# Decoder layer with scan, attention and experts: the last feature's row folded out of the expert weights, and the bias put in its place

## The chip, the core and the metric

The kernel runs on one core of a Trainium2 chip. The metric is the device time of the program in microseconds. The core's engines work from queues of their own and wait for each other at semaphores: TensorE (PE in the rows; PEld its weight loads), VectorE (DVE), ScalarE (ACT), GpSimd (POOL) and SyncE (SP), which issues most DMAs.

## What is computed

The layer takes `x` of 4 x 256 tokens by 256 features and a context of 4 x 256 x 128. It runs attention with 16 heads over a selection of tokens, then a selective scan over the context gated by the result, then eight experts with a top-2 router. Each part ends with a residual sum and a layer norm.

```python
def _layernorm(x, axis=-1, eps=1e-05):
    m = jnp.mean(x, axis=axis, keepdims=True)
    v = jnp.var(x, axis=axis, keepdims=True)
    return (x - m) / jnp.sqrt(v + eps)
...
x = _layernorm(x + attention(x), axis=-1)
x = _layernorm(x + scan(ctx_1024, x), axis=-1)
x = _layernorm(x + experts(x), axis=-1)
...
# experts(x)
router_logits = jnp.einsum('bsh,he->bse', x, router_w) + router_b
...
expert_out = jax.nn.gelu(jnp.einsum('bsh,ehd->ebsd', x, expert_w) + expert_b[:, None, None, :])
combined = jnp.einsum('bse,ebsd->bsd', gates, expert_out)
return jnp.einsum('bsd,df->bsf', combined, out_w) + out_b
```

The experts read the output of the second layer norm. It has no scale or shift, so its 256 features add up to zero, and the last one is minus the sum of the others.

## The kernel before

The 1024 tokens are eight tiles of 128 (`t`, `un`), two to a batch `b`. After loads, input projections and the choice of attended tokens come 16 rounds `r`, written out by hand in the same order for every engine. A round holds four units of the scan (64 in all; unit `i` is half `j` of step `i // 2`, with 512 columns). ScalarE makes the decays (`exp_unit(i)`, two activations, line 738) into a ring of three PSUM banks; GpSimd the inputs (`products`, 1369); VectorE scans (`scan`, 1082) and multiplies by C (`times_c`, 1091); GpSimd adds pairs (`add_pair`, 1379); TensorE adds up the states in bank 0 (`sum_paired`, 397). `exp_unit(i)` waits for the product of unit `i - 3`. `scan(i)` waits for `exp_unit(i)`.

Attention for tile `r - 2` is threaded through the rounds from 2 on: `scores` (406) on TensorE, the maximum `score_max` (1098) on VectorE, its transpose `max_turn` (414), its negative `mTn` on ScalarE (913), `shift` (419), the exponential `Pm` (922), `probs_turn` (426), the copy `PT` (949), and in the round behind `mix_values` (437), `normalise`, `out_turn` (443), `OT` (868) and `out_proj` (449). `scores` of the next tile waits for the `PT` copy of this one. In round 0 ScalarE also spreads the keys (`block_keys`, four parts, line 835), and TensorE computes `values` (511 and 512).

From round 9 on the experts run. `expert_pair(t, q)` computes two experts for a tile, in full precision from parts: every weight and every activation is split into a high part of reduced mantissa (`ew_hi`, `x2h`) and the rest (`ew_lo`, `x2l`). A pair is seven products of 128 x 512: one of `ones2r` with `ho_eb` (571), whose two rows at partitions 64 and 96 hold the two parts of the bias, then high x high (573), high x low (574), twice, and low x high (580), twice. GELU (889) empties the bank; VectorE (1222) or TensorE (593) mixes with the gates; `mixed_turn` (613), `OT` (897) and `mixed_proj` (621) finish a tile. `BANKS` names the PSUM bank of each pair, and a pair waits for the GELU of the last that used it.

`x2_turn`, `x2_high` (879) and `x2_low` (1169) make a batch's parts, and `router(b)` (545) eight small products for the gates. After the last round, tiles 6 and 7 run with nothing beside them but their own mixes; VectorE does all four pairs of a tile there, and the last GELU comes in halves (976). Bank `X` (`psS[:, 4, :]`) lies unused between the first projections and round 7.

## Time and profile before

| | |
|---|---|
| Three timed runs | 249.48, 249.50, 249.88 us; median 249.5 |
| The profiled execution | 245.05 us; span 243.2 us |
| TensorE busy | 211.3 us (87%), 1028 instructions |
| VectorE busy | 219.0 us (90%), 394 instructions |
| ScalarE busy | 158.4 us (65%), 293 instructions |
| GpSimd busy | 171.7 us (71%), 189 instructions |
| Scans | 64, of 1220 ns, started between 35.9 and 207.8 us |
| Mean granted TensorE clock | 0.974 |

The span runs from the first to the last instruction. Busy time is what the instructions took, and where several of TensorE's overlap, it is counted once. A group's mean duration for TensorE holds its latency, so the step from one start to the next says more. The clock is that which TensorE was granted, as a share of 2.4 GHz.

### The profile page before, as it was taken

What the parts mean: (1) busy time and instruction counts of PE and PEld (TensorE: products, weight loads), DVE (VectorE), ACT (ScalarE), POOL (GpSimd) and SP (SyncE); (2) the same over time, 40 slices, a digit from 0 to 9 for tenths busy, and PEclk for the clock granted to TensorE, in tenths of its full rate; (3) what the DMA queues carried; (4) which work ended last, traced back from release to release, by engine and by line L of the source; (5) the groups of instructions that cost most, each with busy time, mean ns of one, the idle gap of its engine ahead of it and who ended that gap; (6) DMA issues with size and microseconds to landing.
All of it is one profiled execution on the core that took longest, in us unless ns stands there. A gap on an engine that the chain in (4) does not pass through costs nothing.

```text
span 243.2 us, 3420 instructions
## 1 busy us (share of the span) xinstructions
PE 211.3 (87%) x1028; PEld 159.2 (65%) x1028; DVE 219.0 (90%) x394; ACT 158.4 (65%) x293; POOL 171.7 (71%) x189
## 2 busy tenths in 40 slices
PE   8799899667889989787979989898797999989991
PEld 6233388334657757555758868687685888878861
DVE  5799999999989999999998999999997999866863
ACT  2896978837767657667564756886676687514530
POOL 4349159999989999949994998875999288413002
PEclk9999999899999999999976999999999999999998
DMA  7995762674733634325164224218050500000001
GB/s 242 380 398 183 161 141 80 154 138 129 143 121 85 125 90 134 97 76 121 53 96 81 72 100 136 39 45 129 23 153 3 126 26 19 3 0 24 22 1 43
DMA packets 21912, 25.49 MB, mean 105 GB/s; under 512 B 1715, under 2 KB 19635, under 8 KB 21764
## 3 DMA queue, kind: packets, MB, share of 16 engines
q1 hardware_dynamic: 20998, 23.57, 37.9%
q10 hardware_dynamic: 896, 1.71, 1.9%
q8 instruction: 8, 0.13, 0.2%
q14 instruction: 10, 0.08, 0.1%
HBM read 24.08 MB, written 1.20 MB: 104 GB/s over the span
## 4 chain that ended last, share of the span: by engine, by line
PE 26%; DVE 18%; ACT 7%; issue 5%; POOL 3%; POOLq 0%; DVEq 0%; ACTq 0%
DVE psS L1082 6%; PE psA L574 4%; PE psA L573 4%; PE psA L580 4%; DVE prods L1091 4%; PE psS L593 3%; PE psA L571 2%; PE psS L397 2%; ACT psS L738 2%; ACT L889 2%; PE psA L437 1%; PE psS L621 1%; POOL dBu L1369 1%; DVE mx L1098 1%; DVE s_wk L1222 1%
## 5 line engine op out<-in xcount | busy, mean ns | idle before, releaser
L1369 POOL TENSOR_TENSOR dBu<-Bb,du 128x512 f32<-128x512 f32 x64 | 80.3, 1276 | 20.1 <-DVE psS L1082 12.2
L1082 DVE TENSOR_TENSOR_SCAN psS<-psS,dBu 128x512 f32<-128x512 f32 x64 | 78.0, 1220 | 1.0 <-ACT psS L738 0.4
L738 ACT ACTIVATE psS<-delta,aneg 128x256 f32<-128x256 f32 x128 | 55.4, 470 | 18.3 <-DVE prods L1091 17.9
L1091 DVE TENSOR_TENSOR prods<-psS,Cb 128x512 f32<-128x512 f32 x64 | 42.9, 672 | 0.0
L1379 POOL TENSOR_TENSOR psm<-prods 128x512 f32<-128x512 f32 x31 | 40.3, 1300 | 1.6 <-DVE prods L1091 1.6
L397 PE MATMUL psS<-psm,s_pkC 128*128 128x256 f32 x124 | 34.1, 400 | 3.5 <-POOL psm L1379 3.5
L397 PEld LDWEIGHTS psS<-psm,s_pkC 128*128 128x128 f32 x124 | 23.4, 199 | 8.3 <-POOL psm L1379 4.5
L1344 POOL TENSOR_SCALAR ve<-mv 128x1 f32<-128x1 f32 (+1 forms) x20 | 4.3, 217 | 31.7 <-DVE mv L1113 20.5
L574 PE MATMUL psA<-ew_lo,x2h 128*128 128x512 f32 x60 | 23.8, 396 | 0.0
L573 PE MATMUL psA<-ew_hi,x2h 128*128 128x512 f32 x60 | 23.7, 394 | 0.0
L580 PE MATMUL psA<-ew_hi,x2l 128*128 128x512 f32 x58 | 18.2, 395 | 0.0
L437 PEld LDWEIGHTS psA<-Vbd,PT 104*128 104x128 f32 x128 | 16.5, 208 | 2.0 <-issue 2.0
L437 PE MATMUL psA<-Vbd,PT 104*128 104x102 f32 (+2 forms) x128 | 17.6, 296 | 0.0
L571 PE MATMUL psA<-ho_eb,ones2r 128*128 128x512 f32 x30 | 14.4, 481 | 3.4 <-ACT ge_more L889 2.7
L889 ACT ACTIVATE ge_more<-psA 128x512 f32<-128x512 f32 x14 | 7.9, 598 | 13.3 <-PE psA L580 12.2
L406 PE MATMUL psA<-bdK,QT 128*128 128x416 f32 x32 | 13.2, 536 | 1.2 <-ACT PT L949 1.1
L1345 POOL TENSOR_TENSOR rs<-ve,mhalf 128x1 f32<-128x1 f32 (+1 forms) x20 | 12.4, 622 | 1.9
L574 PEld LDWEIGHTS psA<-ew_lo,x2h 128*128 128x128 f32 x60 | 11.3, 188 | 2.7
L580 PEld LDWEIGHTS psA<-ew_hi,x2l 128*128 128x128 f32 x58 | 10.9, 188 | 2.7
L573 PEld LDWEIGHTS psA<-ew_hi,x2h 128*128 128x128 f32 x60 | 11.3, 189 | 1.6
L889 ACT ACTIVATE s_xT<-psA 128x512 f32<-128x512 f32 x15 | 8.3, 598 | 5.6 <-PE psA L580 5.5
L998 DVE SCALAR_TENSOR_TENSOR xc<-psS,cwh,xc 128x510 f32<-128x510 f32 (+5 forms) x9 | 8.3, 921 | 3.0 <-ACT xc L766 2.7
(204 smaller groups left out, 451.1 us busy)
## 6 DMA issues: line engine op xcount, KB each, us to landing
Bb<-bc_rows SPq DMA_DIRECT2D x16, 512.0 KB, 7.6
Cb<-bc_rows SPq DMA_DIRECT2D x16, 512.0 KB, 5.5
s_xT<-in_xT SPq DMA_DIRECT2D x2, 512.0 KB, 9.4
dBu<-in_ew SPq DMA_DIRECT2D x2, 512.0 KB, 10.9
s_x<-in_x SPq DMA_DIRECT2D x1, 1024.0 KB, 13.2
out<-th SPq DMA_DIRECT2D x8, 128.0 KB, 1.7
s_pkC<-in_pkC ACTq DMA_DIRECT2D x1, 577.5 KB, 5.6
prods<-in_ew SPq DMA_DIRECT2D x1, 512.0 KB, 7.1
```

Of the source, the lines that this page charges most:

```text
L397: mm = pe.matmul(Y[:, s % 2, :], ident, psm[:, s % 2, h * S:(h + 1) * S], start=False, stop=s % 8 >= 6 and h == 1, skip_group_check=True)
L437: mm = pe.matmul(psA[:, 2, 34 * j:34 * (j + w)], PT[:, j, :], Vbd[:, g:g + w, :, :], start=True, stop=True)
L571: pe.matmul(dst, ones2r[:, :], ho_eb[:, cols], start=True, stop=False)
L573: pe.matmul(dst, hi[:, t % 2, m, :], ew_hi[:, m, cols], start=False, stop=False)
L574: pe.matmul(dst, hi[:, t % 2, m, :], ew_lo[:, m, cols], start=False, stop=False)
L580: mm = pe.matmul(dst, lo[:, t % 2, m, :], ew_hi[:, m, cols], start=False, stop=m == HC - 1)
L738: ins = act.activation(ring(i)[:, h * S:(h + 1) * S], delta[:, e, b * S:(b + 1) * S], ACT.Exp, scale=aneg[:, n:n + 1])
L889: act.activation(ge[i % GE], expert_bank(i), ACT.Gelu_apprx_tanh).then_inc(ge_ok, 1)
L1082: dve.tensor_tensor_scan(ring(i), ring(i), dBu[:, s % 2, j * 512:(j + 1) * 512], 0.0, ALU.mult, ALU.add).then_inc(scan_ok, 1)
L1091: dve.tensor_tensor(prods[:, s % 2, j * 512:(j + 1) * 512], ring(i), Cb[:, r % 2, (i % 4) * 512 % TOK:(i % 4) * 512 % TOK + 512], ALU.mult ...
L1369: pool.tensor_tensor(dBu[:, e, cols].rearrange("p (h l) -> p h l", h=2), Bb[:, r % 2, cols].rearrange("p (h l) -> p h l", h=2), du[:, e, b ...
L1379: pool.tensor_tensor(psm[:, e, :], prods[:, e, 0:512], prods[:, e, 512:1024], ALU.add).then_inc(psm_ok[e], 1)
```

## The change

The change rewrites the experts' and the router's weights on the chip. Feature 255 is minus the sum of the others, so its weight row can be subtracted from all other rows and then left out. Its place (partition 127 of the second half, `m` = 1) is free: the activation there is set to a constant 64 and the weight row to the bias / 64. The seventh product of a pair goes, and with it `ones2r`.

The folding is done in nine parts, `k` = 0 for the router and 1 to 8 for blocks of 512 columns of the weights, all in bank `X`. `fold(k)` adds up high and low part with factors: `same_r` is the identity, `spread_r` takes row 127 off every row, `less_r` is the identity less its last entry's row, `sel_r` moves the bias into row 127. `fold_high(k)` on ScalarE copies the new high part; `left(k)` takes it off in the bank; `fold_low(k)` copies the rest as the new low part. The four factors lie in `x2h[1]`, unused till round 10, and are written ahead of `exp_unit(0)`.

`x2_high` and `x2_low` work on each half by itself, since the second has to write the constant. The copy of the bias rows (929) goes from round 3 to round 2, `sum_paired(16)` ahead of `max_turn` in round 9, and `router(2)` from the start of round 14 to the end of round 13.

```diff
-C_ID, C_WI, C_BQ, C_BI, C_M8, C_IOTA, C_TRI, C_VM, C_VD, C_TR8, C_ON2, C_END = np.cumsum(
-    [0, P, 2 * P, 2, 1, HPC, SLOTS, 2 * S, 2, 2, E * E, P]).tolist()
+C_ID, C_WI, C_BQ, C_BI, C_M8, C_IOTA, C_TRI, C_VM, C_VD, C_TR8, C_SEL, C_MARK, C_END = np.cumsum(
+    [0, P, 2 * P, 2, 1, HPC, SLOTS, 2 * S, 2, 2, E * E, P, 4]).tolist()
+UNIT = 64.0
+BLOCKS = 4
...
+        less_last, all_but_last, unit_last, floor = (c[:, C_MARK + i:C_MARK + i + 1] for i in range(4))
...
+        same_r, minus_r, spread_r, less_r = (x2h[1][:, i // 2, i % 2, :] for i in range(4))
...
+            def fold_router():
+                pe.wait_ge(turn_ok, 1)
+                pe.wait_ge(hi_ok, 1)
+                pe.wait_ge(lo_ok, 1)
+                for w in range(2):
+                    pe.matmul(X[:, 0:E], same_r, rw_both[:, 0, w, :], start=w == 0, stop=False, skip_group_check=True)
+                    pe.matmul(X[:, 0:E], spread_r, rw_both[:, 1, w, :], start=False, stop=w == 1, skip_group_check=True)
+                    mm = pe.matmul(X[:, E:2 * E], less_r, rw_both[:, 1, w, :], start=False, stop=w == 1, skip_group_check=True)
+                mm.then_inc(fold_mm, 1)
+            def left_router():
+                pe.wait_ge(foldh_ok, 1)
+                for m in range(HC):
+                    mm = pe.matmul(X[:, m * E:(m + 1) * E], minus_r, rw_hi[:, m, :], start=False, stop=True,
+                                   skip_group_check=True)
+                mm.then_inc(left_mm, 1)
+            def fold(k):
+                m, cb = (k - 1) // BLOCKS, (k - 1) % BLOCKS
+                cols = slice(cb * 512, (cb + 1) * 512)
+                pe.wait_ge(foldl_ok, k)
...
+                if m == 0:
+                    pe.matmul(X, same_r, ew_hi[:, 0, cols], start=True, stop=False)
+                    pe.matmul(X, same_r, ew_lo[:, 0, cols], start=False, stop=False)
+                    pe.matmul(X, spread_r, ew_hi[:, 1, cols], start=False, stop=False)
+                    mm = pe.matmul(X, spread_r, ew_lo[:, 1, cols], start=False, stop=True)
+                else:
+                    pe.matmul(X, less_r, ew_hi[:, 1, cols], start=True, stop=False)
+                    pe.matmul(X, less_r, ew_lo[:, 1, cols], start=False, stop=False)
+                    mm = pe.matmul(X, sel_r[:, :], ho_eb[:, cols], start=False, stop=True)
+                mm.then_inc(fold_mm, 1)
+            def left(k):
+                m, cb = (k - 1) // BLOCKS, (k - 1) % BLOCKS
+                pe.wait_ge(foldh_ok, k + 1)
+                pe.matmul(X, minus_r, ew_hi[:, m, cb * 512:(cb + 1) * 512], start=False, stop=True,
+                          skip_group_check=True).then_inc(left_mm, 1)
...
             skip_sum(0)
+            fold_router()
...
-                pe.matmul(dst, ones2r[:, :], ho_eb[:, cols], start=True, stop=False)
                 for m in range(HC):
-                    pe.matmul(dst, hi[:, t % 2, m, :], ew_hi[:, m, cols], start=False, stop=False)
+                    if q == 0:
+                        pe.wait_ge(x2h_ok, 2 * (t // 2) + m + 1)
+                    pe.matmul(dst, hi[:, t % 2, m, :], ew_hi[:, m, cols], start=m == 0, stop=False)
...
                     for b in range(B):
                         values(b)
+                    left_router()
+                    fold(1)
...
-                if r == 14:
-                    router(2)
                 if r >= 11:
                     expert_pair(r - 11, 3)
...
-                if r >= 1 and r != 9:
+                if r >= 1:
                     sum_paired(2 * r - 2)
+                if r == 1:
+                    left(1)
+                    fold(2)
+                if r == 2:
+                    fold(3)
                 if 0 <= first < NT:
                     max_turn(first)
...
                     mix_values(second)
+                if 2 <= r <= 6:
+                    left((3, 5, 6, 7, 8)[r - 2])
...
-                if r == 9:
-                    sum_paired(16)
...
                     probs_turn(first)
+                if r == 2:
+                    fold(4)
...
                     out_proj(second)
+                if r in (1, 2):
+                    left(2 * r)
+                if 2 <= r <= 5:
+                    fold(r + 3)
...
                     sum_paired(2 * r - 1)
+                if r == 13:
+                    router(2)
...
+            act.copy(same_r, ident)
+            act.mul(minus_r, ident, -1.0)
+            act.activation(spread_r, ident, ACT.Identity, scale=0.0, bias=less_last)
+            act.activation(less_r, ident, ACT.Identity, bias=less_last).then_inc(turn_ok, 1)
...
+            def fold_high(k):
+                act.wait_ge(fold_mm, k + 1)
+                o, src = folded(k, ew_hi, rw_hi)
+                act.copy(o, src).then_inc(foldh_ok, 1)
+            def fold_low(k):
+                act.wait_ge(left_mm, k + 1)
+                o, src = folded(k, ew_lo, rw_lo)
+                act.copy(o, src).then_inc(foldl_ok, 1)
...
-                act.copy(x2h[b % 2][:, :, :, :].rearrange("p q m t -> p (q m t)"), x2_bank(b)).then_inc(x2h_ok, 1)
+                src = x2_bank(b).rearrange("p (q m t) -> p q m t", q=2, m=HC)
+                act.copy(x2h[b % 2][:, :, 0, :], src[:, :, 0, :]).then_inc(x2h_ok, 1)
+                act.activation(x2h[b % 2][:, :, 1, :], src[:, :, 1, :], ACT.Identity, scale=all_but_last, bias=unit_last
+                               ).then_inc(x2h_ok, 1)
...
                     exp_unit(4 * r + 2)
+                if r == 0:
+                    fold_high(0)
...
+                    fold_high(1)
+                if r == 2:
+                    fold_low(2)
+                if 3 <= r <= 6:
+                    fold_high(r + 2)
...
+                if r == 2:
+                    fold_high(3)
...
+                if r == 1:
+                    fold_low(1)
+                if 2 <= r <= 6:
+                    fold_low((3, 5, 6, 7, 8)[r - 2])
-                if r == 3:
+                if r == 2:
                     act.wait_ge(eb_ld, 32)
                     act.copy(ho_eb[BIAS:P, :], eb_in[BIAS:P, :]).then_inc(eb_ok, 1)
...
                 if r == 0:
+                    fold_low(0)
                     block_keys(1)
+                if r in (1, 2):
+                    fold_high(2 * r)
...
+                if r == 2:
+                    fold_low(4)
...
+                dve.wait_ge(x2h_ok, 2 * b + 2)
+                dve.tensor_tensor(x2l[b % 2][:, :, 0, :], src[:, :, 0, :], x2h[b % 2][:, :, 0, :].bitcast(F32), ALU.subtract
                                   ).then_inc(x2l_ok, 1)
+                dve.scalar_tensor_tensor(x2l[b % 2][:, :, 1, :], src[:, :, 1, :], floor, x2h[b % 2][:, :, 1, :].bitcast(F32),
+                                         ALU.max, ALU.subtract).then_inc(x2l_ok, 1)
...
+    sel = np.zeros((P, P), np.float32)
+    sel[[BIAS, BIAS + 32], P - 1] = 1 / UNIT
+    last = (p == P - 1).astype(np.float32)
+    mark = np.stack([-last, 1 - last, UNIT * last, 2 * UNIT * last - UNIT], 1)
```

The order at three places follows, of before and of after apart. A name in a row is the tile written, then those read; what a row waits for stands in brackets.

ScalarE in round 0, before, from `exp_unit(3)` to `exp_unit(5)` (`bdK` is written by `block_keys`, `psS` by `exp_unit`):

```order
L738 ACTIVATE psS<-delta,aneg 128x256 [waits prod_ok]
L738 ACTIVATE psS<-delta,aneg 128x256
L835 ACTIVATE bdK<-psA,s_pkC 128x8x52 [waits kt_mm]
L835 ACTIVATE bdK<-psA,s_pkC 128x8x52
L738 ACTIVATE psS<-delta,aneg 128x256 [waits prod_ok]
L738 ACTIVATE psS<-delta,aneg 128x256
L835 ACTIVATE bdK<-psA,s_pkC 128x8x52 [waits kt_mm]
L835 ACTIVATE bdK<-psA,s_pkC 128x8x52
L738 ACTIVATE psS<-delta,aneg 128x256 [waits prod_ok]
L738 ACTIVATE psS<-delta,aneg 128x256
```

ScalarE at the same place, after:

```order
L915 CAST rw_both<-psS 128x2x8 [waits fold_mm]
L800 ACTIVATE psS<-delta,aneg 128x256 [waits prod_ok]
L800 ACTIVATE psS<-delta,aneg 128x256
L901 ACTIVATE bdK<-psA,s_pkC 128x8x52 [waits kt_mm]
L901 ACTIVATE bdK<-psA,s_pkC 128x8x52
L800 ACTIVATE psS<-delta,aneg 128x256 [waits prod_ok]
L800 ACTIVATE psS<-delta,aneg 128x256
L920 CAST rw_both<-psS 128x2x8 [waits left_mm]
L901 ACTIVATE bdK<-psA,s_pkC 128x8x52 [waits kt_mm]
L901 ACTIVATE bdK<-psA,s_pkC 128x8x52
L800 ACTIVATE psS<-delta,aneg 128x256 [waits prod_ok]
L800 ACTIVATE psS<-delta,aneg 128x256
```

Two copies of the router parts (`rw_both`) have come in, the second behind `exp_unit(4)` and ahead of `block_keys(1)` and `exp_unit(5)`; it waits for `left_mm`.

TensorE at the end of round 2, before, from `probs_turn(0)` to `scores(1)` (`psm` is a sum of the scan):

```order
L426 MATMUL psA<-s_pkC,Pm 104x128 [waits probs_ok]
L426 MATMUL psA<-s_pkC,Pm 104x128 x7
L397 MATMUL psS<-psm,s_pkC 128x256 [waits psm_ok1]
L397 MATMUL psS<-psm,s_pkC 128x256
L406 MATMUL psA<-bdK,QT 128x416 [waits pT_ok]
L406 MATMUL psA<-bdK,QT 128x416
```

TensorE there, after:

```order
L433 MATMUL psA<-s_pkC,Pm 104x128 x7
L488 MATMUL psS<-ew_hi,x2h 128x512 [waits foldl_ok]
L489 MATMUL psS<-ew_lo,x2h 128x512
L490 MATMUL psS<-ew_hi,x2h 128x512
L491 MATMUL psS<-ew_lo,x2h 128x512
L404 MATMUL psS<-psm,s_pkC 128x256 [waits psm_ok1]
L404 MATMUL psS<-psm,s_pkC 128x256
L502 MATMUL psS<-ew_hi,x2h 128x512 [waits foldh_ok]
L493 MATMUL psS<-ew_hi,x2h 128x512 [waits eb_ok,foldl_ok]
L494 MATMUL psS<-ew_lo,x2h 128x512
L495 MATMUL psS<-ho_eb,sel_r 128x512
L413 MATMUL psA<-bdK,QT 128x416 [waits pT_ok]
```

Between `probs_turn(0)` and the sum stands now `fold(4)`, and between the sum and `scores(1)` stand `left(4)` and `fold(5)`, with waits for ScalarE of their own.

TensorE at the end of round 13 and into round 14, before (`rw_both` is the router, `ew_hi` and `ew_lo` an expert pair):

```order
L397 MATMUL psS<-psm,s_pkC 128x256
L571 MATMUL psA<-ho_eb,ones2r 128x512 [waits ge_ok]
L573 MATMUL psA<-ew_hi,x2h 128x512
L574 MATMUL psA<-ew_lo,x2h 128x512
L573 MATMUL psA<-ew_hi,x2h 128x512
L574 MATMUL psA<-ew_lo,x2h 128x512
L580 MATMUL psA<-ew_hi,x2l 128x512 x2
L545 MATMUL psA<-rw_both,x2h 128x16 [waits x2l_ok]
L545 MATMUL psA<-rw_both,x2l 128x16
```

TensorE there, after:

```order
L404 MATMUL psS<-psm,s_pkC 128x256
L595 MATMUL psA<-rw_both,x2h 128x16 [waits x2l_ok]
L595 MATMUL psA<-rw_both,x2l 128x16
L595 MATMUL psA<-rw_both,x2h 128x16
L595 MATMUL psA<-rw_both,x2l 128x16
L595 MATMUL psA<-rw_both,x2h 128x16
L595 MATMUL psA<-rw_both,x2l 128x16
L595 MATMUL psA<-rw_both,x2h 128x16
L595 MATMUL psA<-rw_both,x2l 128x16
L620 MATMUL psA<-ew_hi,x2h 128x512 [waits ge_ok]
L621 MATMUL psA<-ew_lo,x2h 128x512
L620 MATMUL psA<-ew_hi,x2h 128x512
```

The router stood behind expert pair (3, 2) and stands ahead of it now, and the pair has no product of `ones2r`.

## Rows read from the trace of the kernel before

**Rows 1.** Table by stretch: start:end, length, busy us and instructions by engine, clock, DMA
```profile
core 0: us, PE busy (x) PEld busy (x) DVE busy (x) ACT busy (x) POOL busy (x), PEclk, DMA share, GB/s
35.00:60.00 25.00, 19.09 (x77) 13.44 (x77) 24.77 (x30) 18.37 (x42) 24.08 (x21) 0.93 0.58 131
60.00:110.00 50.00, 42.92 (x237) 31.86 (x235) 48.66 (x77) 34.64 (x70) 43.77 (x50) 1.00 0.42 106
...
172.00:215.00 43.00, 40.94 (x223) 35.25 (x224) 37.97 (x71) 28.47 (x52) 30.32 (x36) 1.00 0.20 50
...
47.00:60.00 13.00, 9.25 (x32) 5.46 (x32) 12.84 (x16) 7.24 (x16) 13.00 (x12) 0.89 0.66 144
124.00:132.00 8.00, 7.77 (x33) 6.98 (x34) 7.54 (x21) 3.61 (x8) 4.93 (x7) 0.57 0.79 120
```

**Rows 2.** Groups by shape: line, engine, operation, count, busy us, mean ns, idle before
```profile
L571 PE MATMUL psA<-ho_eb,ones2r 128*128 128x512 f32 x30 | 14.4, 481 | 3.4 <-ACT ge_more L889 2.7 <-ACT s_xT L889 0.6
...
L889 ACT ACTIVATE s_xT<-psA 128x512 f32<-128x512 f32 x15 | 8.3, 598 | 5.6 <-PE psA L580 5.5
```

**Rows 3.** Timeline of the tail: start, duration, engine, line, operation, count, idle and releaser
```profile
231.37 0.40 PE L571 MATMUL psA<-ho_eb,ones2r 128*128 128x512 f32 x1
...
231.61 0.39 PE L573 MATMUL psA<-ew_hi,x2h 128*128 128x512 f32 x1
...
231.84 0.40 PE L574 MATMUL psA<-ew_lo,x2h 128*128 128x512 f32 x1
...
232.63 1.00 DVE L1222 SCALAR_TENSOR_TENSOR s_wk<-ge_more,gates,s_wk 128x256 f32<-128x256 f32 x2 [1.08 <-ACT ge_more L889]
...
235.55 1.00 DVE L1222 SCALAR_TENSOR_TENSOR s_wk<-ge_more,gates,s_wk 128x256 f32<-128x256 f32 x2 [0.63 <-ACT ge_more L976]
```

**Rows 4.** Timeline around the third router
```profile
185.60 0.50 PE L571 MATMUL psA<-ho_eb,ones2r 128*128 128x512 f32 x1 [1.72 <-ACT ge_more L889]
...
187.37 0.26 PE L545 MATMUL psA<-rw_both,x2l 128*128 128x16 f32 x1
...
187.48 0.26 PE L545 MATMUL psA<-rw_both,x2h 128*128 128x16 f32 x1
...
188.34 0.17 DVE L1180 TENSOR_TENSOR lg<-psA,s_rb 128x16 f32<-128x16 f32 x1 [1.25 <-PE psA L545]
```

**Rows 5.** Timeline of round 0, with the table load ahead of it
```profile
32.29 1.28 ACT L738 ACT_TABLE_LOAD   x1 [1.69 <-DVE delta L1067]
...
41.45 1.10 ACT L835 ACTIVATE bdK<-psA,s_pkC 128x416 f32<-128x416 f32 x2
...
42.43 0.88 ACT L738 ACTIVATE psS<-delta,aneg 128x256 f32<-128x256 f32 x2
...
42.94 0.60 PE L512 MATMUL psA<-PT,th 104*104 104x256 f32 x2
...
43.38 1.03 PE L397 MATMUL psS<-psm,s_pkC 128*128 128x256 f32 x4
...
43.90 1.22 DVE L1082 TENSOR_TENSOR_SCAN psS<-psS,dBu 128x512 f32<-128x512 f32 x1
```

**Rows 6.** Timeline of rounds 2 to 6, maxima, scores and the bias copy, by engine
```profile
51.96 1.01 DVE L1098 TENSOR_REDUCE mx<-psA 128x16 f32<-128x832 f32 x1
...
60.01 1.02 DVE L1098 TENSOR_REDUCE mx<-psA 128x16 f32<-128x832 f32 x1 [0.17 <-PE psA L406]
...
69.93 1.02 DVE L1098 TENSOR_REDUCE mx<-psA 128x16 f32<-128x832 f32 x1 [0.84 <-PE psA L406]
...
79.23 1.01 DVE L1098 TENSOR_REDUCE mx<-psA 128x16 f32<-128x832 f32 x1
...
88.86 1.01 DVE L1098 TENSOR_REDUCE mx<-psA 128x16 f32<-128x832 f32 x1
...
58.31 1.66 PE L406 MATMUL psA<-bdK,QT 128*128 128x416 f32 x4 [1.11 <-ACT PT L949]
...
77.61 1.56 PE L406 MATMUL psA<-bdK,QT 128*128 128x416 f32 x4
...
64.06 1.90 ACT L929 CAST ho_eb<-ge_more 64x2048 fp32r<-64x2048 f32 x1
```

**Rows 7.** Timeline of round 10
```profile
133.88 0.42 DVE L1118 TENSOR_TENSOR th<-psA,s_x 128x256 f32<-128x256 f32 x1 [0.40 <-PE psA L449]
```

More of the change, by code:

```diff
@@ L114, in decoder_layer @@
         s_rb = sb("s_rb", [P, E])
[L115 to L116 removed]
+        sel = c[:, C_SEL:C_SEL + P]
+        sel_r = sb("sel_r", [P, P], F32R)
+        less_last, all_but_last, unit_last, floor = (c[:, C_MARK + i:C_MARK + i + 1] for i in range(4))
         ident = c[:, C_ID:C_ID + P]
@@ L220, in decoder_layer @@
         ew_ld = [sem(f"ld_ew{q}") for q in range(4)]
+        turn_ok, fold_mm, foldh_ok, left_mm, foldl_ok = (sem(n) for n in ("turn_ok", "fold_mm", "foldh_ok", "left_mm", "foldl_ok"))
         dve_step, pool_step, stored = sem("dve_step"), sem("pool_step"), sem("stored")
@@ L637, in _ @@
                 if r in (7, 13):
+                    if r == 7:
+                        pe.wait_ge(foldl_ok, 2 * BLOCKS + 1)
                     y_turns((r - 7) // 3)
@@ L753, in router_high @@
                 act.copy(rw_hi, s_rw[:, :, :])
-                act.copy(ones2r[:, :], ones2[:, :]).then_inc(hi_ok, 1)
+                act.copy(sel_r[:, :], sel).then_inc(hi_ok, 1)
             def copy_importance(n):
@@ L837, in block_keys, with folded @@
                 i.then_inc(bdk_ok, 1)
+            def folded(k, block, router):
+                if k == 0:
+                    return router, X[:, 0:HC * E].rearrange("p (m e) -> p m e", m=HC)
+                m, cb = (k - 1) // BLOCKS, (k - 1) % BLOCKS
+                return block[:, m, cb * 512:(cb + 1) * 512], X
+            def fold_high(k):
[6 more added lines that the diff above has]
+                act.copy(o, src).then_inc(foldl_ok, 1)
             def gate_exp(b):
@@ L1465, in constants @@
         headones[h, h // HPC, h % HPC] = 1
-    return np.eye(P, dtype=np.float32), mask8, iota, tri, own, own * weight[:, None], tri8, ones2, headones.reshape(NH, HC, -1)
+    return np.eye(P, dtype=np.float32), mask8, iota, tri, own, own * weight[:, None], tri8, sel, mark, headones.reshape(NH, HC, -1)
 def chunked(w):
@@ L1479 @@
     at, xa, ff = ({k[len(p):]: v for k, v in g.items() if k.startswith(p)} for p in ("L0_attn_", "L0_xattn_", "L0_ffn_"))
-    ident, mask8, iota, tri, own, weight, tri8, ones2, headones = constants()
+    ident, mask8, iota, tri, own, weight, tri8, sel, mark, headones = constants()
     x = g["x"].reshape(TOK, H)
@@ L1490 @@
     pkC = np.concatenate([ident, np.repeat(chunked(at["Wi"]), P, 2).reshape(P, -1), flat(at["bq"]),
-                          np.broadcast_to(at["bi"].reshape(1, 1), (P, 1)), mask8, iota, tri, own, weight, tri8, ones2], 1)
+                          np.broadcast_to(at["bi"].reshape(1, 1), (P, 1)), mask8, iota, tri, own, weight, tri8, sel, mark], 1)
     dtpT = np.zeros((P, H), np.float32)
```

24 lines of the change are left out of this document (7 added, 17 removed).

## The prediction, made before the changed kernel ran

> **What bounds the kernel now.** The profiled execution took 245.05 us around a span of 243.2 us; the three timed runs have a median of 249.5 us. I make the sum against the profiled execution and carry its difference over to 249.5 unchanged, as the 4.45 us between the two lie outside anything the change touches.
>
> I read the table of busy times by stretch first, then the timeline of single stretches, because a mean share hides which engine is late. [rows 1]: VectorE is busy 24.77 of 25 us between 35 and 60 us and 48.66 of 50 us between 60 and 110. There it is the pace: one scan and one product with C every 1.72 us, and a delay of one scan delays all that follow. TensorE still has room there (42.92 of 50 us), ScalarE more (34.64). From 172 to 215 us TensorE is busy 40.94 of 43 us and is the pace, and at the very end a chain TensorE, GELU, two mixes on VectorE. So the change removes work where TensorE is late, and puts other work where VectorE sets the pace and waits for exponentials from ScalarE.
>
> **What goes.** All 32 bias products `L571`; the trace holds 30 of their records [rows 2]. The mean of 0.48 us is a latency, not a cost: in a stream, products start every 0.23 us (231.37 to 231.61 to 231.84) [rows 3]. So 32 of them occupy TensorE for 7.4 us. The first product of a pair starts up to 0.3 us late by its weight load, but the next one inherits that. Of the 32 I count on the path those between pairs whose end a GELU or the next TensorE work waits for: two in round 10 and 11, four around 172 to 190 us, seven from 190 to 215 us, nine in the tail (expert pair (5,3) and all eight of tiles 6 and 7). That is 22 x 0.232 = 5.1 us. The other ten lie where VectorE's own work sets the pace.
>
> The tail holds its 2.1 us only if VectorE can follow. It begins the mixes of tile 6 at 226.53, runs 8 mixes of about 0.5 us to 230.5, then waits for GELUs (1.08 us at 232.63, 0.63 at 235.55) [rows 3]. With TensorE 2.1 us earlier, the last GELU half is at 233.0, and VectorE, packed without gaps, has finished three quarters of tile 7 by 233.3. It is just able to.
>
> The Trainium skill (TensorE: Matmul & The Clock Gate, Back-to-back issue gap) gives a sustained 131 ns for a product of 512 columns with its weight load. The trace does not agree: 232 ns. By the page's figure the same 22 would be worth 2.9 us, not 5.1; the measured step is used.
>
> **What is moved.** `router(2)`, eight small products, ran between two expert pairs at 187.34 to 188.15, and VectorE waited 1.25 us for it [rows 4]. It now stands ahead of the pair before, where TensorE waited 1.72 us for a GELU bank (183.9 to 185.6). Its input `x2l` is ready at about 184.5, so its 0.8 us fit there; past 185.6 they would not. Gain 0.8. `sum_paired(16)` goes ahead of the maximum's transpose, away from a stretch that ran at a granted clock of 0.57 [rows 1]. VectorE waited 0.40 us for the output projection behind it [rows 7]; GpSimd's queue is nearly as late, so I take 0.3. No DMA is issued elsewhere.
>
> `x2_high` and `x2_low` become two half-size instructions each, four times. On VectorE 0.41 + 0.41 started 0.34 apart, for 0.69 before: 0.1 each, and in the tail TensorE needs only the first half to begin. I take 0.2 together. Late gain: 5.1 + 0.8 + 0.3 - 0.2 = 6.0 us.
>
> **What comes.** Nine folds, for each block of 512 columns: products into bank X, ScalarE copies the high part, one product takes it off, ScalarE copies the low part, and only then may the next fold begin. TensorE gets 4 x 5 + 4 x 4 = 36 products (8.3 us) and eight small ones, ScalarE 16 copies of 128x512 out of PSUM, 0.52 to 0.60 us each by the GELU and copy rows [rows 2, 3, 5], about 8.8 us. Capacity exists; the order in both queues is what costs. Four tiny operations ahead of `exp_unit(0)` are covered by 1.69 us in which ScalarE waited for VectorE [rows 5]; without that cover 1.0 us.
>
> *Round 0.* `fold_router`'s six products follow `skip_sum` on TensorE, which had nothing until 36.0 us, and push everything there back by about 0.55 us (0.11 us each by the router's step [rows 4]). `left_router` stands behind the last value product, which starts at 42.94 and gives way at 43.38 [rows 5]. So it ends at about 44.3. But ScalarE's `fold_low(0)` waits for it right behind `exp_unit(4)`, which ends at 41.5, and queued behind it are `block_keys(1)` and `exp_unit(5)`, until now at 42.43. ScalarE stands for nearly 3 us; `exp_unit(5)` ends at 46.4, and the scan that began at 43.90 begins then: **+2.5**. The bounds: 0 if the values end before 41.5, which the row excludes by two microseconds, and 3.5 if the clock falls.
>
> *Round 1.* The Vbd operation on VectorE (1.2 us) covers the first fold's copies. `left(2)` and `fold(2)` stand ahead of `scores(0)`, which ends about 0.6 late: **+0.6**.
>
> *Round 2.* ScalarE held four exponential units (3.5 us) and 2.1 of attention in 8.1 us (mx at 51.96 to mx at 60.01) [rows 6]. Now five copies and the bias cast of 1.90 us, moved from round 3, come in: 4.9 more. In order: `fold(3)` waits for `fold_low(2)` and holds up `max_turn(0)` by 0.8, so Pm and `exp_unit(11)` are late for scan 11 by **0.5**; `fold_low(3)` and the cast precede `exp_unit(12)`, which had 0.74 us in hand, scan 12 is late by a further **1.5**. Then fold 4, `exp_unit(12)`, `fold_high(4)`, the PT copy, `fold_low(4)` and `fold(5)` run in a row through both engines, and only then `scores(1)`. It began at 58.31 with everything else; by my tally the maximum waits 2.6 us for it: **+2.4**. Here the cost can be from 1 (if half the hand-overs overlap) to 6.
>
> *Rounds 3 to 6.* The cast is gone from round 3, where it had cost VectorE 0.84 us of waiting at 69.93 [rows 6]: I take **-0.4**, as `fold(6)` (three products, 0.7) eats the rest. `fold(7)` and `fold(8)` stand ahead of `scores`: at 79.23 the maximum followed the scores' end (77.61 + 1.56) at once, so **+0.65**; at 88.86 there were 0.4 in hand, but another copy and `left(7)` delay the output projection too: **+0.65**. ScalarE's high copies are hidden in its waits of 0.7 to 1.6 us before mTn. In round 7 and later 1.1 us are in hand and nothing is lost.
>
> Early cost: 2.5 + 0.6 + 0.5 + 1.5 + 2.4 - 0.4 + 0.65 + 0.65 = 8.4 us; bounds 4.5 and 10.5. Nothing after round 6 waits for a fixed time, so no later stall absorbs it.
>
> **The sum.** 245.05 + 8.4 - 6.0 = 247.45, which is 2.4 us above the profiled time: **251.9 us** on the median's scale.
>
> **Rivals.** *Capacity alone counts (faster).* If each fold finds its partner ready, round 0 costs nothing, and round 2 only ScalarE's overfill (3.5 + 2.1 + 4.9 = 10.5 of 8.1 us, 2.4), with 1.0 for the products ahead of scores: 3.4 - 6.0 = -2.6, 246.9 us. For it: ScalarE idles 15 of 50 us. Against it: the row at 43.38. It decides from the point where the early cost is below 6.0. A further push: the folds fill TensorE's gaps. The granted clock was 0.89 between 47 and 60 us. The Trainium skill (TensorE: Matmul & The Clock Gate, What's actually happening) says that the clock follows how busy TensorE has been; by that rule this stretch runs at full clock afterwards. VectorE is its pace, so I would give that at most 0.5 us.
>
> *Ping-pong and an idle clock (slower still).* While TensorE waits for ScalarE's copies, its clock falls as it did at 124 us (0.57), each fold takes twice as long, the early cost is 10.5, and late VectorE (37.97 of 43 us, with less than 1 us of waits a round) gives only 4.5 of the 6.0: +6.0, 255.5 us.
>
> *The bias product only shifts a wait.* If the last GELU bank comes later than TensorE reaches it, pairs begin at the same time and late gain is 3: with 5.5 early +2.5, the same time by another way. A cancellation within 0.5 us (early cost 5.5 to 6.5) is the case of no change.
>
> **Chances.** Forecast (250.5 to 254.5) 0.54, slower still 0.16, faster 0.23, no change 0.07. A difference under 0.2%, 0.5 us, is about what a measurement cannot tell from none. Slower 0.70, same 0.07, faster 0.23. The range goes from 247.0, just within the faster case, to 255.0.
>
> **What would show it.** Round 0: ScalarE idle for 2.5 to 3 us before the `rw_both` low copy at 44 us, scan 5 at 46.4; if scan 5 is at 44, the first term is wrong. Round 3: the second maximum at about 67.6 instead of 60.01; below 64 the chain through both engines was mispriced. Round 7: its maximum 8 us later than 99.20. From the start of round 10 to the end the distance shrinks by 6 us; VectorE's wait of 1.25 us for the router is gone. If rounds 0 to 3 shift by under 3 us, the kernel is faster.

## The result, and the profile after

The changed kernel takes **255.85 us**, median of four runs (255.63 to 257.02); the kernel before, run beside it, 249.64 (249.48 to 249.88). The ratio of comparable runs is **1.042, 95% interval 1.039 to 1.045**: slower. In the traces of this case the first scan starts near 36 us or near 40 us, the late start also where nothing ahead of it was changed; both profiles here have the early start, and the runs of 249.5 us by their length the late one (no trace of them is kept). So every distance below is counted from the first scan. From there the profile of before has 207.3 us left and that of after 217.9: the change costs 10.6 us (245.05 to 255.67 us, profile against profile). I had forecast 2.4.

To see where they arise I took the starts of the 64 scans in both traces, each less its own first scan, and subtracted. "Late by" below is this difference, worked out from the scan rows. Of the changed kernel: 0.0 up to scan 4; 2.4 at scan 5; 5.1 at scan 9; 7.0 at 12; 9.4 at 13; 11.0 at 21; 12.6 at 23; 14.3 at 27; 15.3 at 36; 14.5 at 40; 13.4 at 57; 13.2 at the last scan, 63. Behind the last scan 32.77 us are left, where there were 35.43.

Table by stretch of the changed kernel, with columns as in [rows 1]; it answers to the early part of [rows 1]:

```profile
36.00:47.00 11.00, 10.39 (x54) 8.52 (x52) 8.68 (x11) 7.59 (x20) 10.58 (x9) 1.00 0.50 112
47.00:58.00 11.00, 7.67 (x19) 5.39 (x20) 8.50 (x11) 7.49 (x17) 8.13 (x7) 0.69 0.52 111
58.00:70.00 12.00, 8.64 (x36) 5.40 (x34) 7.73 (x10) 9.73 (x17) 8.19 (x7) 1.00 0.30 87
```

VectorE, busy 24.77 of 25 us in [rows 1], is busy 8.5 of 11 and 7.7 of 12 us. TensorE is not full either, and in the second stretch its granted clock is 0.69. So the loss is made of waits, and the timelines show them. Round 0 and 1, by engine (ScalarE, VectorE, TensorE); it answers to [rows 5] and the first row of [rows 6]:

```profile
44.36 0.17 ACT L920 CAST rw_both<-psS 128x16 fp32r<-128x16 f32 x1 [2.72 <-PE psS L474]
...
46.41 1.23 DVE L1186 TENSOR_TENSOR_SCAN psS<-psS,dBu 128x512 f32<-128x512 f32 x1 [2.32 <-ACT psS L800]
57.14 1.02 DVE L1202 TENSOR_REDUCE mx<-psA 128x16 f32<-128x832 f32 x1 [2.50 <-PE psA L413]
...
45.16 0.39 PE L490 MATMUL psS<-ew_hi,x2h 128*128 128x512 f32 x1
45.40 0.39 PE L491 MATMUL psS<-ew_lo,x2h 128*128 128x512 f32 x1
...
49.65 0.79 PE L502 MATMUL psS<-ew_hi,x2h 128*128 128x512 f32 x1 [3.00 <-ACT ew_hi L915]
51.12 0.80 PE L488 MATMUL psS<-ew_hi,x2h 128*128 128x512 f32 x1 [0.68 <-ACT ew_lo L920]
51.71 0.63 PE L489 MATMUL psS<-ew_lo,x2h 128*128 128x512 f32 x1
52.14 0.63 PE L490 MATMUL psS<-ew_hi,x2h 128*128 128x512 f32 x1
```

The first two rows are the hand-over of the router's parts: ScalarE stands for 2.72 us, and scan 5 starts at 46.41. The third is the first maximum, which waits 2.50 us for TensorE's scores; before, at 51.96, it waited for nothing. The TensorE rows say why: the first left product comes behind an idle 3.00 us, and behind that the fold products start every 0.43 us instead of every 0.23 (45.16 to 45.40).

Rounds 2 and 5 (ScalarE's cast of the bias rows, the scan behind it, the second maximum; then the fourth, the low copy, and VectorE's gate of round 5):

```profile
62.21 1.90 ACT L1028 CAST ho_eb<-ge_more 64x2048 fp32r<-64x2048 f32 x1
...
65.12 1.23 DVE L1186 TENSOR_TENSOR_SCAN psS<-psS,dBu 128x512 f32<-128x512 f32 x1 [1.53 <-ACT psS L800]
...
69.49 1.02 DVE L1202 TENSOR_REDUCE mx<-psA 128x16 f32<-128x832 f32 x1 [2.56 <-PE psA L413]
...
90.31 1.02 DVE L1202 TENSOR_REDUCE mx<-psA 128x16 f32<-128x832 f32 x1 [1.67 <-PE psA L413]
...
95.36 0.59 ACT L920 CAST ew_lo<-psS 128x512 fp32r<-128x512 f32 x1 [0.59 <-PE psS L502]
...
96.92 1.00 DVE L1235 SCALAR_TENSOR_TENSOR s_x<-s_x,th 128x256 f32<-128x256 f32 x1 [1.00 <-ACT s_x L933]
```

Later, against [rows 4] and [rows 3]: the third router's first product, VectorE's use of it, and VectorE's mixes in the tail.

```profile
199.23 0.28 PE L595 MATMUL psA<-rw_both,x2h 128*128 128x16 f32 x1 [1.06 <-DVE x2l L1275]
...
201.81 0.16 DVE L1285 TENSOR_TENSOR lg<-psA,s_rb 128x16 f32<-128x16 f32 x1
...
239.57 3.61 DVE L1327 SCALAR_TENSOR_TENSOR s_wk<-s_xT,gates,s_wk 128x256 f32<-128x256 f32 x7
243.22 0.35 DVE L1325 TENSOR_SCALAR s_wk<-ge_more,gates 128x256 f32<-128x256 f32 x1
243.61 3.61 DVE L1327 SCALAR_TENSOR_TENSOR s_wk<-ge_more,gates,s_wk 128x256 f32<-128x256 f32 x7
```

VectorE's wait of 1.25 us for the router is gone, and in the tail the waits of 1.08 and 0.63 us of [rows 3] too: seven mixes stand in one row of 3.61 us without a gap. From here on VectorE's own work is the end of the kernel. For the groups of [rows 2], the bias products have no row any more, and ScalarE's GELUs cost the same and wait a little less for TensorE (4.6 us for 5.6):

```profile
L975 ACT ACTIVATE s_xT<-psA 128x512 f32<-128x512 f32 x15 | 8.3, 598 | 4.6 <-PE psA L627 4.6
```

Round 10's row [rows 7] has lost its wait of 0.40 us. But the wait is gone as well in the two runs further on that only leave bias products out, so the sum's new place is not what removed it:

```profile
148.50 0.41 DVE L1222 TENSOR_TENSOR th<-psA,s_x 128x256 f32<-128x256 f32 x1
```

### The profile page after: what moved, and what is told of

It is laid out like the page before. It is cut to its first block, busy times and chain, and to the rows that moved or that the text cites. A ratio compares the mean times of both kernels' runs of the same rounds, so it can differ in the third digit from the quotient of the medians.

```text
span 253.9 us, 3476 instructions
## 1 busy us (share of the span) xinstructions
PE 218.6 (86%) x1040; PEld 164.2 (65%) x1040; DVE 222.0 (87%) x398; ACT 168.6 (66%) x319; POOL 171.7 (68%) x189
## 4 chain that ended last, share of the span: by engine, by line
DVE 27%; PE 15%; issue 7%; ACT 4%; POOL 2%; DVEq 0%; POOLq 0%; ACTq 0%
DVE psS L1186 6%; DVE s_wk L1327 5%; DVE prods L1195 4%; PE psS L404 2%; PE psS L640 2%; DVE s_wk L1325 2%; PE psA L620 2%; PE psA L621 1%; PE psA L444 1%; ACT psS L800 1%; PE psA L627 1%; ACT L975 1%; DVE s_ctxT L1297 1%; PE psS L668 1%; POOL rs L1450 1%
## 5 line engine op out<-in xcount | busy, mean ns | idle before, releaser
L800 ACT ACTIVATE psS<-delta,aneg 128x256 f32<-128x256 f32 x128 | 55.4, 471 | 13.4 <-DVE prods L1195 12.9
L620 PE MATMUL psA<-ew_hi,x2h 128*128 128x512 f32 x60 | 26.5, 441 | 3.1 <-ACT ge_more L975 1.8
L404 PEld LDWEIGHTS psS<-psm,s_pkC 128*128 128x128 f32 x124 | 24.3, 205 | 7.1 <-POOL psm L1484 2.6
L1202 DVE TENSOR_REDUCE mx<-psA 128x16 f32<-128x832 f32 x8 | 8.2, 1020 | 7.5 <-PE psA L413 7.5
L1450 POOL TENSOR_TENSOR rs<-ve,mhalf 128x1 f32<-128x1 f32 (+1 forms) x20 | 12.4, 619 | 1.9
L627 PEld LDWEIGHTS psA<-ew_hi,x2l 128*128 128x128 f32 x58 | 10.9, 189 | 2.6
L433 PE MATMUL psA<-s_pkC,Pm 128*104 128x128 f32 x64 | 11.0, 329 | 0.5 <-ACT Pm L1017 0.5
```

Of the source, the lines that this page charges most:

```text
L404: mm = pe.matmul(Y[:, s % 2, :], ident, psm[:, s % 2, h * S:(h + 1) * S], start=False, stop=s % 8 >= 6 and h == 1, skip_group_check=True)
L620: pe.matmul(dst, hi[:, t % 2, m, :], ew_hi[:, m, cols], start=m == 0, stop=False)
L627: mm = pe.matmul(dst, lo[:, t % 2, m, :], ew_hi[:, m, cols], start=False, stop=m == HC - 1)
L800: ins = act.activation(ring(i)[:, h * S:(h + 1) * S], delta[:, e, b * S:(b + 1) * S], ACT.Exp, scale=aneg[:, n:n + 1])
L1450: pool.tensor_tensor(rs[:, t:t + n], ve[:, t:t + n], mhalf[:, t:t + n], ALU.pow).then_inc(done, n)
```

## Experiments

Lengths in what follows are from the first scan, against the kernel before: the changed kernel is +10.6 us.

**Late part alone.** The folds are left out and the bias products too, so neither the bias nor the last feature's correction is computed.

```
-            fold_router()
+            pe.wait_ge(turn_ok, 1)
...
-                    left_router()
-                    fold(1)
...
-                    fold_low(0)
```

> Leaves out the folds: fold_router, left_router, fold, left, fold_high and fold_low are gone, the bias copy is back in round 3, the rest is the changed kernel. The weights stay unfolded and have no bias, so its output isn't the reference's. Theory 1 (the early hand-overs between TensorE and ScalarE cost 14.4 us by scan 27, the late part gains): faster than before by 4 to 6 us, about 245 us on the scale of 249.6. Rival (the bias products and the halved x2 copies give nothing or cost): within 1 us of before, and the 14 us are then spread over the late part too.

**Early part alone.** The folds stay; the bias product is back in each pair, and the router and the sum stand where they stood.

```
+                pe.matmul(dst, sel_r[:, :], ho_eb[:, cols], start=True, stop=False)
...
-                if r == 13:
-                    router(2)
```

> The folds as in the changed kernel, but each pair has its seventh product back (sel_r with ho_eb as its first), and router(2) and sum_paired(16) stand where they stood before. The extra product adds the bias / 64 to one column more, so its output isn't the reference's. Theory 1: slower than the changed kernel by 4 to 6 us, about 261 us. Rival (late part gives nothing): the same as the changed kernel, 256 us.

**The two reorderings alone**, in the kernel before.

```
-                if r == 14:
-                    router(2)
...
-                if r >= 1 and r != 9:
+                if r >= 1:
```

> The kernel before with router(2) and sum_paired(16) in their new places alone. By my terms -0.8 and -0.3 us: 248.5 us. If the router's place is worth what the scans of the changed kernel show (1.26 us between scans 56 and 57): -1.3. If the new place makes TensorE late for the pair: no change or +0.5.

Measured: late part alone -2.5 us, ratio 0.985 (0.979 to 0.991), where 4 to 6 us of gain were expected; early part alone +13.4 us, 1.065 (1.060 to 1.069), 2.8 us more than the changed kernel; reorderings alone -1.3 us, **0.993 (0.990 to 0.995)**. The two halves add up: 13.4 - 2.5 = 10.9 against 10.6. So the early cost was underestimated and the late gain overestimated, both. That they add up so well is in part luck, as the terms inside differ: the early part alone, with the late start, is 11.9 us late at scan 27 and not 14.3, and loses another 1.4 us at scan 57.

In the late part alone, 1.0 us is lost at scan 21 and 0.9 gained at scans 39 and 40, and the last scan is 0.15 late; the whole gain lies behind it (32.75 us for 35.43). Of the reorderings' 1.3 us, 0.9 arise at scan 57, behind the router. The 0.9 at scans 39 and 40 are not theirs: they stand in every other trace, also in the three that leave `sum_paired(16)` in its old place. They belong to the trace of before, whose clock was 0.57 there (124 to 132 us, [rows 1]). So no run shows a gain from that move.

**The router's parts early.** `left_router` ahead of the value products.

```
                 if r == 0:
+                    left_router()
                     for b in range(B):
                         values(b)
-                    left_router()
```

> The changed kernel with left_router ahead of values instead of behind them, so that fold_low(0) finds its product ready. Theory 1: scan 5 starts at 44.0 instead of 46.4 and the whole is 2.4 us shorter, 253.4 us. Rival (the early part is bound elsewhere, by TensorE's reduced clock or the later folds): scan 5 earlier, but the time less than 1 us shorter.

Measured +4.3 us, 252.81 us, ratio 1.023 (1.014 to 1.031). The scans are on time up to scan 10: not only scan 5's 2.4 us are gone, but scan 9's 2.6 as well. The rest stays: 5.3 us up to scan 13 (4.3 in round 2 of the changed kernel) and 3.8 us more by scan 27. The last scan comes 6.2 us earlier than in the changed kernel. Of these 4.1 stand at scan 12; 1.2 come at scan 21 and 1.0 at scan 36, where the changed kernel ran at half clock and this one did not, so the move itself is worth about 4 us.

Why scan 9's too? Either because the fold chain of round 1 is free to start on time, or because TensorE's clock, which was down behind the idle 3.00 us, now stays up. The next two tell these apart in the changed kernel itself: TensorE multiplies a tile of zeros in that gap, and the output is as it was.

```
                 if r == 1:
+                    for _ in range(12):
+                        pe.matmul(Y[:, 0, :], zz[:, :], u[:, 0, 0:S], start=False, stop=False, skip_group_check=True)
                     left(1)
```

> The changed kernel, with 12 more products on TensorE (a zero weight tile, 256 columns of u, added to the skip sum) put between the first pair's sum and the first left product of round 1, where TensorE idled 3.00 us in the changed kernel. The output is unchanged, since they add zeros. Theory A (the fall of the granted clock behind that idle time prices the start of the maxima): the clock stays at full in the stretch from 47 to 58 us, the fold products step at 0.23 instead of 0.43 us, the maximum of scores waits for TensorE under 1 us instead of 2.50, and scan 9 lies at +2.4 to +3.2 against the kernel before instead of +5.08. Theory B (the fold products and their hand-overs alone price it, whatever the clock): scan 9 stays at +4.8 or later, since the filler can only delay what stands behind it.

> The changed kernel with 6 filling products in place of 12 (they took 0.44 us each, so some 2.7 us of the 3.00 us idle). Theory A (clock): no step at scan 8, full clock from 47 to 58 us, the wait of the first maximum under 1 us, scan 9 at +2.5 to +3.5 rather than +5.08 or the +4.50 with 12. Theory B (the fold hand-overs alone): scan 9 at +4.5 or more.

TensorE and VectorE with twelve:

```profile
46.48 5.34 PE L705 MATMUL psS<-u,zz 128*128 128x256 f32 x24
...
52.72 0.50 PE L489 MATMUL psS<-ew_hi,x2h 128*128 128x512 f32 x1 [0.68 <-ACT ew_lo L923]
53.06 0.40 PE L490 MATMUL psS<-ew_lo,x2h 128*128 128x512 f32 x1
53.30 0.40 PE L491 MATMUL psS<-ew_hi,x2h 128*128 128x512 f32 x1
...
56.53 1.02 DVE L1206 TENSOR_REDUCE mx<-psA 128x16 f32<-128x832 f32 x1 [1.17 <-PE psA L414]
```

With six, TensorE, VectorE, and the table by stretch around it, and then the second maximum:

```profile
50.14 2.75 PE L705 MATMUL psS<-u,zz 128*128 128x256 f32 x12
53.30 0.51 PE L503 MATMUL psS<-ew_hi,x2h 128*128 128x512 f32 x1 [0.41 <-ACT ew_hi L918]
...
58.40 1.03 DVE L1206 TENSOR_REDUCE mx<-psA 128x16 f32<-128x832 f32 x1
...
50.00:62.00 12.00, 9.91 (x40) 6.51 (x38) 11.83 (x14) 8.88 (x20) 10.23 (x10) 1.00 0.58 127
...
73.00 1.02 DVE L1206 TENSOR_REDUCE mx<-psA 128x16 f32<-128x832 f32 x1 [4.01 <-PE psA L414]
```

And the early part alone, which has the early order and the late start of the run with six but no filler, at the first and the fourth maximum:

```profile
59.84 1.02 DVE L1205 TENSOR_REDUCE mx<-psA 128x16 f32<-128x832 f32 x1 [1.65 <-PE psA L413]
...
91.78 1.02 DVE L1205 TENSOR_REDUCE mx<-psA 128x16 f32<-128x832 f32 x1 [0.59 <-PE psA L413]
```

Twelve were too many: each of these fp32 products stands as two records (24), they end 1.8 us past the old end of the gap, and scan 8 is 0.7 late by them. Even so the steps are 0.23 us again, the maximum waits 1.17 us for 2.50, and scan 9 adds 1.3 us where it had added 2.6. Six fit: the clock is 1.00, the maximum waits for nothing, and scan 9 adds 0.2 us. Here the start has to be the same: the run with six starts late, and so does the early part alone, where scan 9 adds 1.75 us, with the same idle 2.99 us ahead and a clock of 0.86 from 50 to 62 us. So more work on TensorE made what follows earlier, by 1.3 us with the early start and by 1.55 with the late one: that part is the clock's, **shown**, in one execution of each. That all but 0.2 of the changed kernel's 2.6 are the clock's is likely, not shown.

The filler gave no gain in the end: with twelve the kernel is +11.6, with six +8.7 us, but at scan 27 the run with six is 12.4 late and the early part alone 11.9. Both fillers lost 3.9 us at scan 13 instead of 2.4. That again is the clock: it stood at 0.82 (62 to 70 us, with twelve) and 0.79 (66 to 74 us, with six), where the changed kernel had 1.00, and the second maximum waits 4.12 and 4.01 us for its scores instead of 2.56. The stretch of half clock had moved, not gone.

**Low copies behind the tanh**, in addition to the early router parts: `fold_low(7)` and `(8)` behind `gate_tanh` on ScalarE.

```
-                if 2 <= r <= 6:
+                if 2 <= r <= 4:
                     fold_low((3, 5, 6, 7, 8)[r - 2])
...
                     gate_tanh(fourth)
+                if r in (5, 6):
+                    fold_low(r + 2)
```

> The kernel with left_router early, and in rounds 5 and 6 fold_low stands behind norm1 and gate_tanh instead of ahead of them. Theory 2 (VectorE's waits of 1.0 and 0.56 us before gate_z, and the late output projection, come from ScalarE waiting at fold_low for left, which stands behind mix_values on TensorE): the steps of 1.68 at scan 23 and 1.68 at scan 27 shrink to under 0.5 each, the span from the first scan is about 2.5 us shorter. Rival (these steps come from ScalarE's total work or from fold(k) ahead of scores): the steps stay within 0.5 of their size.

Measured +3.9 us, 251.99 us, ratio 1.020 (1.007 to 1.033; two comparable runs only, 250.95 and 253.02). The steps of 1.7 us at scans 23 and 27 are zero. The low copy now stands behind what VectorE waits for, and VectorE's gate has no wait:

```profile
95.26 0.42 ACT L933 ACTIVATE s_x<-th 128x256 f32<-128x256 f32 x1
95.58 0.57 ACT L920 CAST ew_lo<-psS 128x512 fp32r<-128x512 f32 x1
...
95.79 0.42 DVE L1237 SCALAR_TENSOR_TENSOR s_x<-s_x,th 128x256 f32<-128x256 f32 x1
```

So a copy of 0.59 us that waits 0.59 for its product costs 1.7 us of the scans' time if the gate is queued behind it. The total fell by 0.4 instead of 3.4, as other places took it back: 1.1 us more at scan 13 and 0.7 at scan 25, and of the 1.3 us that the version before gained at scan 57 only 0.1 came. Scans 13 and 57 again lie behind stretches of low clock that the other trace has not (0.79 from 66 to 74 us, for one).

**One fold a round**, with the early router parts: folds 3 to 8 in rounds 2 to 7, where three stood in round 2.

```
-                if r == 2:
-                    fold(3)
+                if 2 <= r <= 6:
+                    fold(r + 1)
...
+                if r == 7:
+                    pe.wait_ge(y2_ok, 1)
+                    fold(8)
```

> A version meant to keep the gain and lose the cost: left_router early; one fold a round, fold(3) to fold(7) in rounds 2 to 6 between the sum and max_turn, its high copy between mTn and Pm, its low copy behind the PT copy; fold(8) in round 7 in bank X between residual2(0) and x2_turn(0); the bias copy back in round 3. Theory 3 (only the order of the hand-overs costs): early cost 1 to 2 us instead of 14.3, the whole 1 to 3 us faster than before, about 244 us where before is 246. Rival (ScalarE's 8.8 us of copies cost by themselves): early cost 5 us or more, slower than before.

Measured +0.45 us in the profile, ratio **0.991 (0.984 to 0.998)**. Scan 27 is 3.9 late instead of 14.3, which lies between the 1 to 2 us expected and the rival's 5. Most of what is left stands at scan 11 (1.3, the fold is ahead of the first maximum's transpose) and scan 23 (1.7).

**The folds behind the maxima's shift**, the high copies behind the exponentials, in rounds 2 to 6 of the spread version:

```
-                if 2 <= r <= 6:
-                    fold(r + 1)
...
                     shift(first)
+                if 2 <= r <= 6:
+                    fold(r + 1)
```

> The spread version (router parts early, one fold a round in rounds 2 to 7), and in rounds 2 to 6 the fold products stand behind the shift of the maxima, ScalarE's high copy behind the first half of the next exponentials, the left product behind the second pair's sum, the low copy behind the copy of PT. Theory A (the price left in the spread version is work that stands ahead of the maxima on TensorE and of the shifted exponentials on ScalarE): the steps +1.27 at scan 11 and +1.7 at scan 23 go to under 0.5 each, early cost about 1.3 instead of 3.93, from scan 0 about -2 us against the kernel before, ratio about 0.99. Theory B (ScalarE has no place for these copies wherever they stand): the steps move to other scans and the sum at scan 27 stays at 3 us or more.

Measured +1.2 us, ratio 0.997 (0.993 to 1.002), no difference. It is theory A for round 2 (scans 11, 12 and 13 are at 0.0) and theory B after it: 0.7 by scan 16, 1.7 at scan 23, 1.8 at 27, 0.7 at 29, 5.0 in all at scan 30. A place that is free in one round is on the path in another.

**Each round by itself**: of the three placements the one that cost least in each round.

```
+                if r == 2:
+                    fold(r + 1)
...
+                if r in (4, 5):
+                    fold(r + 2)
...
+                if r in (4, 5, 6):
+                    fold_low(r + 1)
```

> A mixture by rounds of the placements that cost nothing so far: router parts early; fold 3 behind the shift of round 2, as in the version behind the maxima; folds 4 and 5 ahead of the maxima of rounds 3 and 4, as in the spread version; folds 6 and 7 at the ends of rounds 4 and 5, with their high copies ahead of the maxima and their low copies behind the tanh, as where the low copies stood behind the tanh; fold 8 in round 7. Theory A (each step belongs to one hand-over, and the steps add): +0.5 at scan 15, at most +0.7 near scan 25, early cost under 1.5, last scan at 0 to +0.7, from scan 0 -2 to -2.6 us against the kernel before, ratio 0.988 to 0.992. Theory B (the work as such needs time on ScalarE and VectorE wherever it stands): early cost 3 us or more again.

Measured -1.9 us, runs of 242.19 to 247.63 us, ratio **0.991 (0.986 to 0.997)**: faster than the changed kernel, and 0.9% faster than the one before. The early cost is 1.9 us (0.5 at scan 15, 0.7 at 21, 0.7 at 25), with the clock at 1.00 through all of it; at the last scan it is 0.8 late. The reorderings alone, without any fold, gave -1.3 us and 0.993 (0.990 to 0.995): the two intervals overlap, so no run shows that the folds in their best places gain anything beyond these.

**The late gain taken apart**, in the kernel before, with the bias products left out (and so no bias) in the tail alone, then in the rounds alone.

```
+                if i < 23:
+                    pe.matmul(dst, ones2r[:, :], ho_eb[:, cols], start=True, stop=False)
```

> The kernel before without the bias product of pair (5,3) and of the eight pairs of tiles 6 and 7; their bias is left out, so its output isn't the reference's. Theory 4 (only the tail's products lie on the path): 9 x 0.232 = 2.1 us faster, the part behind the last scan 33.3 us instead of 35.4. Rival (the halved x2 copies made the tail's 2.7 us): less than 1.5.

> The kernel before without the bias products of the 23 pairs of rounds 9 to 15; their bias is left out, so its output isn't the reference's. Theory 4: VectorE is the pace there, under 0.5 us up to the last scan. Rival (my prediction's count: 13 of them on the path): 3 us.

In the tail: 33.38 us behind the last scan instead of 35.43, so 2.05 us; in all -0.9 us, as 1.7 us arose at scans 13 and 36; ratio 0.996 (0.989 to 1.003). In the rounds: 0.7 us lost at scan 13, and then nothing up to scan 56 that the run without the tail's products has not too, but for 0.55 us gained at scans 55 and 56; at scan 57 2.0 us lost; behind the last scan 34.69 us instead of 35.43, so 0.74 gained; in all +0.7 us, ratio 0.9965 (0.991 to 1.002). The third router there (TensorE, then VectorE):

```profile
187.45 0.36 PE L545 MATMUL psA<-rw_both,x2h 128*128 128x16 f32 x1
187.66 0.36 PE L545 MATMUL psA<-rw_both,x2l 128*128 128x16 f32 x1
...
188.73 0.77 PE L574 MATMUL psA<-ew_hi,x2h 128*128 128x512 f32 x1
189.30 0.63 PE L575 MATMUL psA<-ew_lo,x2h 128*128 128x512 f32 x1
189.73 0.63 PE L574 MATMUL psA<-ew_hi,x2h 128*128 128x512 f32 x1
...
188.91 0.17 DVE L1181 TENSOR_TENSOR lg<-psA,s_rb 128x16 f32<-128x16 f32 x1 [2.23 <-PE psA L545]
```

The small products step by 0.21 us where they stepped by 0.11 [rows 4], the large ones by 0.43: half clock, shortly after an idle 1.88 us of TensorE in place of the 1.72 of [rows 4]. VectorE waits 2.23 us for the router in place of 1.25.

## Why the prediction was wrong

The direction and most mechanisms were right, the size was not: 251.9 forecast, 255.85 measured, outside the range of 247.0 to 255.0. On the profile's scale I summed to 247.45 and 255.67 came, 8.2 us more. That the time as forecast is off by only 3.9 has to do with the start: I carried 4.45 us over to the slower runs of before, and the changed kernel's four runs all took about as long as its profiled one. So it is luck, too, that the slower rival's 255.5 lies next to the measured time: its sum gave +6.0 from the first scan, and +10.6 came. Early 14.3 us were lost where I had 8.4; late 3.7 were gained (1.0 between scans 27 and 63, 2.7 behind) where I had 6.0.

- *Round 0, +2.5*: 2.4 to 2.5 (1.8 to 1.9 with the late start). The wait for the router's parts, its length (2.72) and scan 5 at 46.4 came as written, by reading both queues in order. Its price did not end there.
- *Round 1, +0.6*: 2.6. **This step failed.** I priced `left(2)` and `fold(2)` at the step of full clock. But TensorE waits 3.00 us ahead of them, and behind that its clock is halved for some 6 us: the filling products show at least 1.3 of the 2.6 to be this, and up to 2.4 if the 0.2 us that was left with six holds for the early start as well. I had the mechanism, as the rival "ping-pong and an idle clock", with 2.1 us for all folds together and 0.16 as its chance.
- *Round 2, +0.5, +1.5 and +2.4*: 0.3, 1.6 and 2.4. Right, term by term, by a tally of both queues. The second maximum came at 69.49 where I had said 67.6, by what rounds 0 and 1 had added.
- *Rounds 3 to 6, +0.9*: 4.9. **This failed too.** The round without the cast gave 0.3 (I had 0.4). At the fourth maximum 1.9 us were lost instead of 0.65 (scan 21). The term was right for full clock; what I had left out was the clock: in three traces with the same `fold(7)` ahead of the scores and a clock of 1.00 there (the early part alone, the router's parts early, six filling products) the maximum waits 0.59 us and scan 21 adds 0.7; in the two with 0.86 from 80 to 92 us (the changed kernel and twelve filling products) it waits 1.67 and scan 21 adds 1.9. The late part alone, with no fold at all, loses 0.95 us at this scan behind such a stretch. And I overlooked the low copies in the middle of rounds 5 and 6: with VectorE's gate queued behind them, 1.7 us each. I had looked only at the high copies ("hidden in its waits") and at `scores`. This is the larger part, 3.3 of the 4.9, and the run with the copies behind the tanh shows it.
- *Nothing after round 6*: no stall there absorbed anything, as written; scan 36 even adds 1.0 us, as in all five traces with a stretch of half clock right ahead of it and in none of the others. The maximum of round 7 came at 113.63 instead of 99.20, 14.3 us later with 0.1 for the start; I had said 8.
- *Bias products, 22 on the path, 5.1*: 3.3, as far as the traces show. **The nine in the tail are right** (2.05 for 2.1). **The thirteen in the rounds failed**: I had 3.0 us for them, and leaving out all of the rounds' products gave 0.55 us by scan 56 and 0.74 behind the last scan, with 2.0 lost between at half clock. This is near the rival "only shifts a wait", which I had at 3 us of late gain. TensorE's busy share of 40.94 of 43 us misled me: it was busy, but, as I read it, VectorE had work of its own and TensorE had banks to wait for; that reason is argued, not shown.
- *Reorderings, 0.8 + 0.3*: the router's is right, 0.9 at scan 57 in the run of them alone and 1.3 in the changed kernel. But it comes only at full clock: four traces with the new place and half clock behind scan 56 gain 0.2 us at most there. The sum's 0.3 is not shown by any run.
- *Halves of x2, -0.2*: the early part alone has the halves and the old products, though it waits for both halves, and its tail is 0.13 us longer. With it the tail's gain of 2.7 adds up: 2.05 by the tail's bias products, 0.74 by the rounds', less 0.13.
- *Capacity alone counts*, the faster rival: wrong for this order, and right for another. With the same products and copies, spread and placed round by round, the early cost is 1.9 us and the kernel is faster, by 1.9 us where the rival had 2.6. Its early 3.4 was even too high.

## What to carry to other kernels

Work that "fits the gaps" by busy time costs by its places in the queues: the same folds cost 14.3 us in one order (11.9 in another trace of the same order) and 1.9 in another. For each instruction that waits on another engine, list what stands behind it on its own engine, and who waits for that; here each place that was overlooked cost 1.7 us. Price the stretches in which TensorE sets the pace at half clock as well, and put the difference into the range: here it was 0.7 to 2.0 us a stretch. And before taking work off an engine, ask whether the next wait there ends any earlier: in the rounds it hardly did, in the tail it did. Before a step between two traces is put down to an edit, see whether it also stands in traces without that edit.
